# Check column set once, its maximum taken for seven groups at a time, and a separate compare for the 25th block

### What is the reference?

```python
edge_index = jnp.stack([src, dst])
deg = jnp.maximum(jax.ops.segment_sum(jnp.ones(dst.shape, jnp.float32), dst, num_segments=3125), 1.0)
h = jnp.maximum(_layernorm(x, axis=-1), 0.0)
x = x + _L0_gnn_ref(h, edge_index, ...)                # agg = segment_sum(x[src], dst) / count, twice
h = jnp.maximum(_layernorm(x, axis=-1), 0.0)
x = x + _L1_gnn_ref(h, src, dst, edge_type_4, ...)     # three steps, sums by edge type
h = jnp.maximum(_layernorm(x, axis=-1), 0.0)
x = x + _L2_gnn_ref(h, edge_index, ...)
h = jnp.maximum(_layernorm(x, axis=-1), 0.0)
x = x + _L3_gnn_ref(h, ..., deg, deg, src, dst)
```

### What was edited?

The ones of the check column are written once ahead of the loop, for both slots, where a memset in every group wrote them. The compare of a group then covers 24 blocks, and a second small compare fills the 25th. The maximum over the check column, before one for every group over 32 bytes, is taken twice a column, over the seven buffers of a side. The buffers cleared ahead of the loop are those of a side; the maxima after the loop are one in place of three. One call is added behind the build, on VectorE: `general("l0a")`, whose body is under a branch on the flag that is not taken with these inputs.

```diff
-        rowmax = sb("rowmax", [P, NG + 3], F32)
+        rowmax = sb("rowmax", [P, 2 * (NCH + 1)], F32)
...
-        check = [z[:, NB * GD:HC * GD] for z in stage]
+        checks = [z.rearrange("p (z c d) -> p z c d", z=HG, d=GD)[:, :, NB, :] for z in stages]
...
-            for z in range(SS - 3, SS):
-                link(v.memset(check[z], 0))
-
-            def most(z, g):
-
-                return v.tensor_reduce(rowmax[:, g], check[z % SS], AX.X, ALU.max)
+            link(v.memset(checks[1][:, 4:HG, :], 0))
+            link(v.memset(ohh[:, :, :, HC // 2 - 1, 1:2], 1.0))
+
+            def most(side, at):
+
+                return v.tensor_reduce(rowmax[:, at], checks[side], AX.XY, ALU.max)
             with dve.Fori(0, NCH) as i:
                 for gr in range(GC):
...
-                    v.tensor_tensor(ohh[:, s], pairs(HC), key(KH, HC), ALU.is_equal).then_inc(S("oh_h"), 1)
+                    v.tensor_tensor(ohh[:, s, :, 0:HB // 2, :], pairs(HB), key(KH, HB), ALU.is_equal)
+                    v.tensor_scalar(ohh[:, s, :, HB // 2, 0:1], keys[:, KH, group, 0:1], float(NB), None, ALU.is_equal).then_inc(S("oh_h"), 1)
                     dve.wait_ge(S("batch_mm"), i * (GC * GQ) + (gr + 1) * GQ)
                     v.tensor_tensor(ohp[:, s].rearrange("p w (c two) -> p w c two", two=2), pairs(P), key(KP, P), ALU.is_equal)
 
-                    dve.wait_ge(S("oh_h"), n * 2 + 1)
-                    v.memset(ohh[:, s, :, HC // 2 - 1, 1:2], 1.0).then_inc(S("oh_h"), 1)
-                    most(gr - 3, bass.ds(n, 1))
-                    dve.wait_ge(S("oh_h"), n * 2 + 2)
+                    if gr == 2:
+                        most(1, bass.ds(i, 1))
+                    if gr == HG + 2:
+                        most(0, bass.ds(i + (NCH + 1), 1))
+                    dve.wait_ge(S("oh_h"), n + 1)
...
-            for z in range(3):
-                link(most(NG - 3 + z, slice(NG + z, NG + z + 1)))
-            v.tensor_reduce(fl[:, 1:2], rowmax[:, :], AX.X, ALU.max).then_inc(S("fl_a"), 1)
+            link(most(1, slice(NCH, NCH + 1)))
+            v.tensor_reduce(fl[:, 1:2], rowmax[:, 1:2 * NCH + 1], AX.X, ALU.max).then_inc(S("fl_a"), 1)
...
+            general("l0a")
             product(0, lambda b0, n, p3: scaled_sum(b0, n, hn, rdeg_nm, p3, hT))
```

### What did one profiled run look like?

One profiled execution on the slowest core, in us unless ns is written; L12 is line 12 of the kernel. 1 busy time (PEld: TensorE's weight loads), 2 busy tenths in 40 slices (PEclk: granted clock), 3 DMA queues, 4 the chain that ended last, 5 costly groups with the idle time before them and its releaser, 6 DMA issues.

```text
span 1761.4 us, 25296 instructions
## 1 busy us (share of the span) xinstructions
PE 1595.4 (91%) x9228; PEld 958.5 (54%) x9228; DVE 602.9 (34%) x1258; ACT 361.8 (21%) x532; POOL 28.1 (2%) x39
## 2 busy tenths in 40 slices
PE   1369999989969999999999999999999998899797
PEld 0258888885635555555555555455555556455444
DVE  3899999854482000001000000200000005224422
ACT  0366666641031111111000000200000001110000
POOL 2300000000000000000000000000000000000000
PEclk9679999989989999999999999999999999899899
DMA  6235555552423333332433333233333320233322
GB/s 161 80 91 146 148 150 150 140 161 99 168 71 127 127 127 130 130 131 99 164 130 130 130 130 129 99 131 126 126 125 124 125 91 1 81 148 113 116 102 98
DMA packets 131985, 213.86 MB, mean 121 GB/s; under 512 B 59140, under 2 KB 115195, under 8 KB 117583
## 3 DMA queue, kind: packets, MB, share of 16 engines
q1 hardware_dynamic: 124848, 203.93, 34.0%
q0 software_dynamic: 1568, 5.82, 1.1%
q10 hardware_dynamic: 5502, 3.19, 0.8%
HBM read 170.77 MB, written 42.14 MB: 121 GB/s over the span
## 4 chain that ended last, share of the span: by engine, by line
PE 78%; DVE 11%; issue 7%; ACTq 2%; DVEq 1%; ACT 1%; DMA 0%
PE ps L622 59%; PE ps L730 4%; PE ps L521 3%; DVE hr L1061 1%; DVE ring L1188 1%; PE ps L493 1%; ACTq L796 1%; DVE ring L1198 1%; PE ps L740 1%; PE ps L739 1%; PE ps L736 1%; PE ps L734 1%; PE ps L735 1%; PE ps L738 1%; DVE bst L1038 1%
## 5 line engine op out<-in xcount | busy, mean ns | idle before, releaser
L622 PE MATMUL ps<-ring,op 128*128 128x448 fp8e4 x5488 | 1047.5, 354 | 16.3 <-DVE op L1070 12.7
L622 PEld LDWEIGHTS ps<-ring,op 128*128 128x128 f16 x5488 | 537.8, 98 | 526.7 <-issue 19.4
L1443 DVE TENSOR_TENSOR tmp<-ps,T 128x448 f32<-128x448 f32 x21 | 13.1, 625 | 752.0 <-PE ps L730 752.0
L521 PE MATMUL ps<-ring 128*128 128x104 f16 x1568 | 164.3, 273 | 27.1 <-DVE ring L1198 23.6
L521 PEld LDWEIGHTS ps<-ring 128*128 128x128 f16 x1568 | 142.5, 114 | 45.1 <-DVE ring L1198 36.8
L967 ACT ACTIVATE tmp<-ps 128x448 f32<-128x448 f32 x84 | 45.5, 541 | 547.3 <-PE ps L622 547.2
L1190 DVE TENSOR_TENSOR ring<-iota,tmp 128x2048 f16<-128x2048 f16 x98 | 119.5, 1219 | 8.8 <-PE ps L521 8.8
L1198 DVE TENSOR_TENSOR ring<-ring,T 128x1664 f16<-128x1664 f16 x98 | 100.5, 1025 | 13.7 <-DVE ring L1193 1.9
L903 ACT ACTIVATE ring<-ps 128x832 uint16<-128x832 f32 x98 | 79.6, 864 | 37.9 <-PE ps L521 37.5
L903 ACT ACTIVATE hr<-ps 128x832 uint16<-128x832 f32 x98 | 79.7, 865 | 36.7 <-PE ps L521 36.3
L971 ACT ACTIVATE tmp<-ps,brz 128x448 f32<-128x448 f32 x21 | 13.3, 634 | 271.6 <-PE ps L738 271.6
(11 more groups left out here) (240 smaller groups left out, 1014.0 us busy)
## 6 DMA issues: line engine op xcount, KB each, us to landing
ring<-adjacency SPq DMA_DIRECT2D x112, 1400.0 KB, 6.0
adjacency<-ring SPq DMA_DIRECT2D x49, 384.0 KB, 2.7
adjacency<-hr SPq DMA_DIRECT2D x49, 384.0 KB, 2.7
adjacency<-ring SPq DMA_DIRECT2D x98, 8.0 KB, 2.3
adjacency<-hr SPq DMA_DIRECT2D x98, 8.0 KB, 2.3
out<-x_nm SPq DMA_DIRECT2D x1, 1536.0 KB
T<-in_dst SPq DMA_DIRECT2D x1, 390.6 KB
T<-in_src SPq DMA_DIRECT2D x1, 390.6 KB
```

What stands on the lines that cost most here:

```text
L521: t = mm(ps[:, q * 2 + w % QW // 4, at:at + OC].rearrange("p (k c two) -> p k c two", k=KM, two=2), ohp[:, s, w, :], oho[:, s, w, :, :, :] ...
L622: t = mm(ps[:, bank, 0:CH].rearrange("p (g d) -> p g d", d=GD), op[:, b, r, :], ring8[:, slot, b], start=(b == 0 and r == 0), stop=(b == HB))
```

### What were the times without the change?

| what | value |
|---|---|
| time, median of 3 runs (lowest to highest) | 1767.92 us (1767.42 to 1768.36) |
| the profiled execution's own time | 1763.75 us |
| its span | 1761.4 us |
| busy: PE, DVE, ACT, POOL | 1595.4, 602.9, 361.8, 28.1 us |
| 170 to 260 us, inside the build: PE, DVE, ACT busy of 90 us | 83.96, 82.64, 59.20 us |
| 260 to 350 us, inside the build: PE, DVE, ACT busy of 90 us | 84.47, 81.43, 58.17 us |
| DMA share in these two stretches | 0.54, 0.53 |

### What was predicted before the run?

VectorE was taken to bound the build, with TensorE nearly equal after the change; 1768 us less about 17 us over 7 columns, plus 1 us for the branch, gives 1752 us, range 1744 to 1760.

### What happened to the run time?

Change in run time: -1.3%.

| | before | after |
|---|---|---|
| time, median of four runs (lowest to highest) | 1768.14 us (1767.42 to 1768.36) | 1746.59 us (1742.74 to 1748.80) |
| ratio, 95% interval | | 0.9874 [0.9856, 0.9891] |
| the profiled execution's own time, span | 1763.75, 1761.4 us | 1742.74, 1740.3 us |
| one column of the build, 14 groups, in the steady part | 39.20 us | 36.43 us |
| busy in such a column: PE, DVE, ACT | 36.74, 35.84, 25.77 us | 36.00, 34.54, 25.76 us |

What follows compares the result with a forecast made beforehand.

Steps and rivals of the forecast that it cites:

- VectorE sets the pace of the build: Build of the adjacency counts, 98 groups in 7 columns: VectorE busy throughout, 2.69 us a group, while TensorE waits for its product.
- most of its saving reaches the end: Build: VectorE's column falls from 37.6 to about 35 us; a column saves about 2.4 us, 7 columns about 17 us.
- about 0.3 us a group goes: Each build group: maximum and memset removed, 0.24 us, plus overlap of the product with the long compare's tail, about 0.08 us.
- some 0.1 us comes back: Each build group: the added compare over 16 elements costs an estimated 0.1 us after overlap.
- the gap of 0.24 us ahead of the product: VectorE, from the long compare's end to the product's start in each group: 0.24 us, taken by the maximum and the memset.
- VectorE's stall after the extra matmuls: Build columns: VectorE's wait after the extra matmuls, about 1.5 us each of 6 times, should grow to about 2 us.
- The way to no gain: Build: each group's three stores from one queue, or TensorE, already hold it near 2.69 us; 1769 us; within 0.2%: 0.06.
- the added branch: The branch added after the build costs under 1 us.
- the shorter closing maxima: Maxima after the build loop: being shorter, they hide behind the last half sum.

### Why was the prediction right?

- **The main cause.** In the build, VectorE's product `oho` waited in each group (one turn of the inner loop) for a small memset issued just ahead of it on the same engine (only a maximum lay between), and the change leaves it with a wait that is met long before. The number that shows it: with the change made but its small compare moved from ahead of the long compare to right ahead of the product, which then waits for it, the kernel executes the same work and took 1769.7 us, ratio 1.0011 [0.9999, 1.0024] to the kernel before, where the change as made gives 0.9874 [0.9856, 0.9891].
- **That VectorE sets the pace of the build, and that most of its saving reaches the end: right.** A column, 14 groups of the build, fell from 39.20 to 36.43 us. Five steady columns give 5 x 2.77 = 13.9 us. At their start the kernel is 3.9 us ahead (the further products of the second column, L501, begin at 144.30 in place of 148.22 us): 0.3 us of it is there before the first compare, the rest comes from 17 groups. The groups behind them, to the last of the 16 matmuls of a group (L521), give another 2.3 us.
- **That about 0.3 us a group goes and some 0.1 us comes back: nearly right in size.** The group was forecast at 2.46 us and lasts 2.42 us. The small compare costs 0.08 us ahead of the next start (0.1 was estimated), the maximum over seven buffers about 0.29 us twice a column (0.35 was estimated). The column gains 2.77 us where 2.4 was forecast; over 7 columns that is 2.6 us, the largest part of the 5.4 us between the forecast 1752 us and the measured 1746.6 us. The 2.4 us do not follow from the forecast's own terms: VectorE's column from 37.6 to 35 us is 2.6 us, and a stall longer by 0.5 us leaves 2.1. Without its stall, VectorE's column went from 37.7 to 34.5 us (39.20 - 1.46 and 36.43 - 1.90), 3.2 us, of which the stall took back 0.4.
- **That the gap of 0.24 us ahead of the product is what the maximum and the memset take: wrong in its reason.** The sum took the whole gap, so it came out right, but 0.13 of the 0.24 us was idle time, a wait that the forecast did not see. That the change removes this wait along with the memset was luck. What the forecast said of the overlap came true: the product now starts 0.09 us ahead of the end of the long compare. With the maximum for seven groups at a time alone the kernel took 1766.99 us beside 1767.28 us: the gap stays at 0.23 us, 0.15 us of it idle behind the memset's end. With the wait gone and the maximum in every group it took 1749.89 us. By the reason given, the first of these would have gained, as the maximum is 0.17 us of work in every group, and the second would have lost more than half of the gain.
- **That VectorE's stall after the extra matmuls grows to about 2 us: right.** It went from 1.46 us (7.3 over 5 between 170 and 350 us) to 1.9 us (9.5 over 5): VectorE comes sooner to the slot that TensorE still reads.
- **The way to no gain, that the stores or TensorE already hold the group at 2.69 us: did not happen.** The DMA share in a column rose only from 0.54 to between 0.56 and 0.61, and ScalarE, which fills the staging buffers that the stores empty, waited there almost only for TensorE's L521 (38.0 of 40.2 us of its idle time ahead of the packing, in the kernel after). TensorE had 2.5 us to spare in a column and now has 0.4 us (36.00 busy of 36.43 us). The same matmuls were recorded with 36.74 us busy before, so busy time includes some waiting, and how far it can still shrink is not shown. By these numbers little is left for a faster VectorE alone; this was not tried.
- **That the added branch costs under 1 us, and that the shorter closing maxima bring nothing: nothing in the traces speaks against either.** From the end of the last L521 to the conversion of the flag pass 7.22 us in both kernels. From that conversion to the first matmul of the aggregation (L622) pass 24.43 us before and 22.81 us after, so a cost of the branch, if there is one, is hidden there. Of these 1.6 us, 1.55 are the 50 small matmuls that turn the row of degrees into columns (L604), which the last section shows; without them 13.64 and 13.57 us are left.

On the wait, the Trainium skill, "VectorE: DVE Perf Modes", section "The DRAIN you can't avoid", reports that a semaphore after each of eight chained copies costs nothing extra, and its "Rules for kernel authors" say to minimize the count of operations, "not sems". This case's traces differ from that rule: with the count of operations unchanged, a wait for the instruction issued just ahead cost 0.28 us in a group of 2.70 us, and the measurement decides. Whether each of the eight copies also waited for the one ahead of it the page does not say, and no run here repeats them. The same page's section "The DRAIN you can't avoid" in the Trainium skill also says that a next operation that is not held starts earlier; the traces agree, with starts some 0.08 us ahead of the recorded end where nothing was waited for.

### What carries over to other kernels?

On an engine that sets the pace, look for an instruction that waits for the one issued just ahead of it on the same engine; here, putting a long independent operation between a tiny producer and its reader was worth 0.28 us a group, more than the producer's own work. Read such a gap by start times and by the idle column, not by durations: the summed durations of the group fell by 0.02 us, its length by 0.27 us. A small operation that fills a wait was free here: taking the maximum away alone brought nothing (1766.99 beside 1767.28 us). Its price shows only when the wait is gone, in the length of a group: 2.51 us with the maximum in every group, 2.42 us with it twice a column. The times of these two, ratios 0.9902 [0.9877, 0.9927] and 0.9874 [0.9856, 0.9891] to the kernel before, point the same way, but their intervals overlap.

### What did the runs show of the hardware that was not expected?

- A wait of VectorE for its own preceding instruction leaves 0.15 us of idle time after that instruction's recorded end, the same behind a memset of 0.07 us and behind a compare of 0.20 us, and it takes away the overlap of about 0.08 us with which most instructions here follow each other. The memset itself does not overlap the long compare either: it starts at that one's recorded end (289.33 us with the maximum taken twice a column alone), though what it waits for, the first compare of the group, had ended 1.1 us earlier. The reason was not looked for.
- Recorded durations of small VectorE instructions are far above what they cost in a row: 0.19 us recorded and 0.08 us to the next start for the compare of 16 elements, 0.17 and 0.09 us for the maximum over 32 bytes.
- The 50 small matmuls of L604 behind the build took 10.79 us in the trace before, all at a granted clock of 0.50, and 9.24 us after, with 0.93 in the first 2 us and 0.50 behind; TensorE had executed hardly anything for 3 us ahead of them in both (0.16 us busy). The code there is the same, so 1.6 of the 21.1 us between the two spans came from when the clock fell in these executions. In the three other kernels L604 took 9.37 us (small compare next to the product), 8.80 us (maximum in every group) and 10.54 us (maximum for seven groups at a time alone).

```profile
core 0: us, PE busy (x), PEclk, DMA share, GB/s
...
381.00:384.00 3.00, 0.16 (x1) 0.83 0.00 0
384.00:386.00 2.00, 1.88 (x9) 0.50 0.34 61
```

```profile
361.00:364.00 3.00, 0.16 (x1) 1.00 0.00 0
364.00:366.00 2.00, 1.99 (x17) 0.93 0.36 61
366.00:368.00 2.00, 2.00 (x11) 0.50 0.77 286
```

The first rows are TensorE's stretches in the trace before, the second those in the trace after (start and end, length, busy time and instructions, granted clock, DMA share, GB/s): after, 17 instructions in 2 us mostly at the full clock of 2.4 GHz, then 11 in 2 us at half of it, 1.2 GHz; before, 9 in the first 2 us, at half of it from the start. What decides the moment of the fall was not tried.
